# Projections and attention in one program: the projection pieces behind the fourth score of a step, the value block behind the second

### What does this kernel compute?

```python
def _L0_xattn_ref(x, cross_input, ...):        # x has been layer-normalised
    q = _heads(x @ Wq + bq); k = _heads(x @ Wk + bk); v = _heads(x @ Wv + bv)
    att = jnp.where(causal, einsum('bhqd,bhkd->bhqk', q, k) * scale, -inf)
    y = einsum('bhqk,bhkd->bhqd', softmax(att), v)
    qc = _heads(x @ Wcq + bcq)
    kc = _heads(cross_input @ Wck + bck); vc = _heads(cross_input @ Wcv + bcv)
    y = y + einsum('bhqk,bhkd->bhqd', softmax(einsum('bhqd,bhkd->bhqk', qc, kc) * scale), vc)
    return y @ Wp + bp
x = x + _L0_xattn_ref(_layernorm(x), ctx_512, ...)
x = x + _L0_ffn_ref(_layernorm(x), ...)        # router, best 2 of 8 experts
```

### Which lines change?

The program of the projections goes away. Attention's program begins with a front: all of batch 0, the normalised and transposed rows of all four batches and six jobs of batch 1, woven with the maxima of group 0. The other 42 jobs, 63 matmul chunks, are placed one chunk each behind the fourth score of steps 0, 2, 4, 6, 8 and 10 of the first eleven groups. A finished piece is copied by ScalarE, then split by GpSimd, then stored. The projections' tiles lie in the space of the expert weights and of `y_all`, so the weights load later. The weighting moves behind the second score, three banks rotate for scores where four did, and the transpose of the cross maxima moves from step 0 to step 1.

```diff
+    items = [("stats", 0), ("norm", 0), split_job(0, "kc", 0, 0), ("turn", 0, 0), ("turn", 0, 1),
+             split_job(0, "q", 0), split_job(0, "k", 0), ("stats", 1), split_job(0, "qc", 0), ("norm", 1),
...
+    beside = half_of_batch(0, 1)
+    for u in range(SELF_UNITS):
+        items.append(("max", u))
+        if u % 3 == 2:
+            items.append(beside.pop(0))
...
+FILL_STEPS = (0, 2, 4, 6, 8, 10)
+FILL_I = 3
+_places = [(n, step) for n in range(NG) for step in FILL_STEPS]
+_chunks = [(f, c) for f, job in enumerate(FILL) for c in range(chunks_of_job(job))]
+FILL_CHUNK = dict(zip(_places, _chunks))
...
-BANKS = 4
-ROWS_AT = {1: (0, GH - 1), 0: (KS + 4, 1)}
+BANKS = 3
+ROWS_AT = {1: (1, GH - 1), 0: (KS + 4, 1)}
...
# GpSimd
+            def split_fill(n, steps):
+                for step in steps:
+                    if (n, step) not in FILL_DONE:
+                        continue
+                    f = FILL_DONE[n, step]
+                    job, at = FILL[f], NF + f
+                    reached_apart(pool, fill_copied, f + 1, pool_passed)
+                    slot_free(pool, at, pool_passed)
+                    if job[0] == "split":
+                        hi, lo = parts[at % SLOTS][:, 0, :], parts[at % SLOTS][:, 1, :]
+                        pool.tensor_copy(rounded(hi), raw[f % RAWS][:, :]).then_inc(fill_step, 1)
+                        pool.wait_ge(fill_step, sum(j[0] == "split" for j in FILL[:f + 1]))
+                        pool.tensor_tensor(rounded(lo), raw[f % RAWS][:, :], hi, ALU.subtract).then_inc(fill_split, 1)
...
             def group(n, slot, k, prev, nxt):
                 reached_apart(pool, neg_split, n * 2 + 2, pool_passed)
                 mask_probs(n, 0)
+                split_fill(n, (0,))
+                mask_probs(n, 1)
                 send_rows(1, n, slot)
-                mask_probs(n, 1)
                 mask_probs(n, 2)
+                split_fill(n, (2,))
                 mask_probs(n, 3)
...
                 if nxt:
                     split_maxima(0, n + 1)
+                    split_fill(n, (4, 6))
                     send_rows(0, n + 1, 1 - slot)
+                    split_fill(n, (8,))
                     place_values(n + 1, 1 - slot, k + (slot == 1))
+                    split_fill(n, (10,))
                     split_maxima(1, n + 1)
...
# ScalarE
+                        if (step, i) == (step, GH - 1) and (n, step) in FILL_DONE:
+                            copy_fill(FILL_DONE[n, step])
...
# TensorE
+            def fill(f, c):
+                if c == 0:
+                    inputs_loaded(FILL[f])
+                    reached(pe, fill_copied, f)
+                ins = project(FILL[f], ps_fill, c)
+                if c == chunks_of_job(FILL[f]) - 1:
+                    ins.then_inc(fill_ready, 1)
...
-                    if i == GH - 1 and step >= LAG:
+                    if i == FILL_I and (n, step) in FILL_CHUNK:
+                        fill(*FILL_CHUNK[n, step])
+                    if i == 1 and step >= LAG:
                         weigh(n, step - LAG, slot)
-                    elif i == GH - 1 and prev:
+                    elif i == 1 and prev:
                         weigh(n - 1, STEPS - LAG + step, 1 - slot)
...
-        first_stacks = Stacks(ctx, nc, 0)
-        build_projections(nc, a, scr, first_stacks)
-        build_attention(nc, scr, first_stacks, y_all, (a, w_gate, w_down, experts_loaded))
+        build_attention(nc, a, scr, y_all, w_gate, w_down, experts_loaded)
```

More of the change, by code:

```diff
@@ L136, in rounded @@
     return t.bitcast(F32R)
[L139 to L146, removed]
@@ new lines, with split_job, value_job, chunks_of_job @@
+CHUNKS_OF_JOB = {"q": CH, "k": CH, "qc": CH, "kc": 1}
+def split_job(b, name, m, blk=0):
+    return ("split", b, name, m, blk)
+def value_job(b, tile):
+    return ("value", b, tile)
+def chunks_of_job(job):
+    if job[0] == "split":
+        return CHUNKS_OF_JOB[job[2]]
+    return 1 if job[2] >= KS else CH
+def half_of_batch(b, m):
+    jobs = [split_job(b, n, m) for n in ("q", "k", "qc")] + [split_job(b, "kc", m, blk) for blk in range(TC // T)]
+    return jobs + ([] if m else [value_job(b, t) for t in range(0, STEPS, 2)])
@@ new lines, in front_items @@
+def front_items():
+    items = [("stats", 0), ("norm", 0), split_job(0, "kc", 0, 0), ("turn", 0, 0), ("turn", 0, 1),
+             split_job(0, "q", 0), split_job(0, "k", 0), ("stats", 1), split_job(0, "qc", 0), ("norm", 1),
+             split_job(0, "kc", 0, 1), value_job(0, KS), ("turn", 1, 0), ("turn", 1, 1), value_job(0, 0),
+             ("load_self", 0), ("stats", 2), value_job(0, KS + 2), ("norm", 2), value_job(0, 2),
+             ("turn", 2, 0), ("turn", 2, 1), value_job(0, KS + 4), ("stats", 3), value_job(0, KS + 6), ("norm", 3),
+             ("turn", 3, 0), ("turn", 3, 1)]
+    beside = half_of_batch(0, 1)
[3 more added lines that the diff above has]
+            items.append(beside.pop(0))
+            if u == 5:
+                items.append(("load_cross", 0))
+    assert not beside
+    items += [("rows", 0, 0), ("load_ctx", 2), ("load_self", 1)]
+    beside = list(FRONT_OF_1)
+    for u in range(SELF_UNITS, 2 * SELF_UNITS):
+        items.append(("max", u))
+        if (u - SELF_UNITS) % 3 == 0:
+            items.append(beside.pop(0))
+            if u == SELF_UNITS + 6:
+                items.append(("load_cross", 1))
+    assert not beside
+    return items
@@ L419, with front_count, nth, needed_by @@
 ROWS = NSPLIT * GH * QT
+FRONT = front_items()
+FRONT_BANKED = [it for it in FRONT if it[0] in ("split", "value", "turn", "rows")]
+FRONT_AT = {it: at for at, it in enumerate(FRONT_BANKED)}
+FRONT_BANKS = 4
+def front_count(item):
+    return sum(it[0] != "rows" for it in FRONT_BANKED[:FRONT_AT[item] + 1])
+def nth(item):
+    return [it for it in FRONT_BANKED if it[0] == item[0]].index(item)
+FRONT_JOBS = [it for it in FRONT if it[0] in ("split", "value")]
+FILL = [job for b in range(B) for m in range(2) for job in half_of_batch(b, m) if job not in FRONT_JOBS]
+STAGED = FRONT_JOBS + FILL
+STAGED_AT = {job: at for at, job in enumerate(STAGED)}
+SLOTS = 4
+NF = len(FRONT_JOBS)
+RAWS = 2
+FILL_STEPS = (0, 2, 4, 6, 8, 10)
[3 more added lines that the diff above has]
+FILL_CHUNK = dict(zip(_places, _chunks))
+FILL_DONE = {place: f for place, (f, c) in FILL_CHUNK.items() if c == chunks_of_job(FILL[f]) - 1}
+FILL_GROUPS = max(n for n, step in FILL_CHUNK) + 1
+def needed_by(n, kind):
+    b, m = n // (H // GH), n % (H // GH) * GH * D // P
+    if kind == 0:
+        jobs = [split_job(b, "q", m), split_job(b, "k", m)]
+    else:
+        jobs = [j for j in half_of_batch(b, 0) if j[0] == "value"]
+        jobs += [split_job(b, "qc", m)] + [split_job(b, "kc", m, blk) for blk in range(TC // T)]
+    return max(STAGED_AT[j] for j in jobs)
+LAST_CTX = {b: max((j for j in STAGED if j[1] == b and (j[0] == "value" and j[2] >= KS or j[2] == "kc")),
+                   key=lambda j: STAGED_AT[j]) for b in range(B)}
+TOPK = 2
+HID = 512
+HC = HID // P
 PROBS = 3
 LAG = 2
-BANKS = 4
-ROWS_AT = {1: (0, GH - 1), 0: (KS + 4, 1)}
-BANK_JOBS = [("rows", 0, 0)]
+BANKS = 3
+ROWS_AT = {1: (1, GH - 1), 0: (KS + 4, 1)}
+BANK_JOBS = []
 for _n in range(NG):
@@ L515, in sem, with carve @@
             return ctx.enter_context(nc.semaphore(name))
-        stacks = [first_stacks, Stacks(ctx, nc, 1)]
+        def carve(t, at, n):
+            return t[:, at:at + n]
+        half = E // 2 * CH * 2 * HID
+        low = E // 2 * HC * C
+        x_in = [carve(w_gate, b * QT * C, QT * C).rearrange("p (j c) -> p j c", j=QT) for b in range(B)]
+        xn = [carve(w_gate, (B + i) * QT * C, QT * C).rearrange("p (j c) -> p j c", j=QT) for i in range(2)]
+        xnT = [carve(w_gate, (B + 2) * QT * C, CH * T).rearrange("p (c t) -> p c t", c=CH)]
+        for g in (12, 8):
+            xnT.append(y_all[:, g:g + 4, :, :].rearrange("p g q f -> p (g q f)").rearrange("p (c t) -> p c t", c=CH))
+        xnT.append(carve(w_gate, half, CH * T).rearrange("p (c t) -> p c t", c=CH))
+        parts = [carve(w_gate, half + (1 + i) * 2 * T, 2 * T).rearrange("p (s t) -> p s t", s=NSPLIT)
+                 for i in range(SLOTS)]
+        raw = [carve(w_gate, half + (1 + SLOTS) * 2 * T + i * T, T) for i in range(RAWS)]
+        ctx_in = [carve(w_gate, half + (2 + SLOTS + i) * 2 * T, TC) for i in range(2)]
+        assert (4 + SLOTS) * 2 * T <= half
+        w_in = {n: carve(w_down, low + i * CH * C, CH * C).rearrange("p (c n) -> p c n", c=CH)
+                for i, n in enumerate(("q", "k", "v", "qc"))}
+        wc_in = {n: carve(w_down, low + 4 * CH * C + i * C, C) for i, n in enumerate(("kc", "vc"))}
+        b_row = {n: carve(w_down, low + 4 * CH * C + (2 + i) * C, C) for i, n in enumerate(("v", "vc"))}
+        b_col = {n: sb(f"b_{n}", [P, CH]) for n in ("q", "k", "qc", "kc")}
+        stats = sb("stats_a", [P, QT, 6])
+        mean_var = [sb(f"mean_var_a{i}", [P, QT, 2]) for i in range(2)]
```

(269 more changed lines are left out.)

293 lines of the change are left out of this document (47 added, 246 removed).

### What did one profiled run look like?

How to read it: one execution, slowest core, us unless ns; L and a number is a source line. 1 busy time by engine, 2 the same in 40 slices (tenths; PEclk the granted TensorE clock), 3 DMA queues, 4 the chain that set the end, 5 groups by cost and what they waited for, 6 DMA issues and landing times. The chain is left out here.

```text
span 1043.9 us, 16800 instructions
## 1 busy us (share of the span) xinstructions
PE 927.1 (89%) x5163; PEld 488.9 (47%) x5164; DVE 632.1 (61%) x1269; ACT 473.5 (45%) x990; POOL 277.8 (27%) x496
## 2 busy tenths in 40 slices
PE   5999399999999999999999999967747999999994
PEld 3555254444444344444443444326744655656562
DVE  4763486778887887788877987505571233232331
ACT  2332025667666766676667766762201111111110
POOL 3000411221222122321232132203002545555452
PEclk9999556999999999999999999988557999999997
DMA  5998542533453335442544244005200222222221
GB/s 207 349 355 253 211 75 72 111 65 96 89 132 70 82 97 112 84 101 64 132 89 87 85 101 123 2 20 168 81 1 20 46 45 43 48 40 45 45 40 20
DMA packets 58672, 101.94 MB, mean 98 GB/s; under 512 B 11856, under 2 KB 33104, under 8 KB 57584
## 3 DMA queue, kind: packets, MB, share of 16 engines
q1 hardware_dynamic: 48848, 90.09, 31.2%
q0 software_dynamic: 9760, 11.05, 6.4%
HBM read 63.72 MB, written 36.83 MB: 96 GB/s over the span
## 5 line engine op out<-in xcount | busy, mean ns | idle before, releaser
L733 DVE TENSOR_REDUCE neg_max<-ps_max 128x1 f32<-128x512 f32 (+3 forms) x768 | 427.3, 616 | 89.5 <-PE ps_max L782 60.5
L709 ACT ACTIVATE probs<-ps_bank 128x512 f32<-128x512 f32 (+3 forms) x768 | 363.9, 552 | 167.8 <-PE ps_bank L814 85.9
L788 PE MATMUL ps_max<-k_cross,q_cross 48*128 48x512 f32 x512 | 213.8, 488 | 11.2 <-DVE neg_max L733 0.4
L830 PE MATMUL ps_sum<-probs,values 128*32 128x512 f32 (+3 forms) x1536 | 188.5, 564 | 0.1
L814 PE MATMUL ps_bank<-q_cross,k_cross 50*128 50x512 f32 x512 | 170.6, 443 | 0.0
L1495 PE MATMUL ps_gate<-w_gate,xT_e 128*128 x312 | 150.3, 605 | 1.1 <-ACT xT_e L1452 1.1
L814 PEld LDWEIGHTS ps_bank<-q_cross,k_cross 50*128 50x128 f32 x512 | 85.9, 188 | 90.1 <-ACT probs L709 68.9
L788 PEld LDWEIGHTS ps_max<-k_cross,q_cross 48*128 48x128 f32 x512 | 91.6, 193 | 76.4 <-DVE neg_max L733 68.8
L773 PE MATMUL ps_max<-k_self,q_self 48*128 48x128 f32 (+3 forms) x256 | 85.4, 396 | 25.1 <-POOL mask_q L607 18.7
L1455 ACT ACTIVATE gelu<-ps_gate 128x512 f32<-128x512 f32 x39 | 23.3, 598 | 181.8 <-PE ps_gate L1495 181.8
L1473 DVE TENSOR_SCALAR y_out<-ps_y,slot_weight 128x256 f32<-128x256 f32 x39 | 18.9, 484 | 125.8 <-PE ps_y L1511 125.8
(11 more groups left out here) (198 smaller groups left out, 941.6 us busy)
## 6 DMA issues: line engine op xcount, KB each, us to landing
k_cross<-scr_kc SPq DMA_DIRECT2D x96, 128.0 KB, 4.6
scr_kc<-parts SPq DMA_DIRECT2D x16, 512.0 KB, 6.2
w_gate<-in_gating_w SPq DMA_DIRECT2D x8, 1024.0 KB, 4.9
scr_v<-v_out SPq DMA_DIRECT2D x12, 512.0 KB, 5.6
q_self<-scr_q SPq DMA_DIRECT2D x96, 64.0 KB, 2.2
k_self<-scr_k SPq DMA_DIRECT2D x96, 64.0 KB, 2.2
q_cross<-scr_qc SPq DMA_DIRECT2D x96, 64.0 KB, 2.3
values_in<-scr_v SPq DMA_DIRECT2D x16, 384.0 KB, 6.2
```

The source lines that it names most:

```text
L709: act.activation(probs[step % PROBS][:, head_at(step, i), off:T], bank("score", n, step * GH + i)[:, off:T], ACT.Exp, scale=SCALE)\
L733: dve.tensor_reduce(neg_max[kind][:, c, at:at + 1], scores, AX.X, ALU.max, negate=True).then_inc(max_done, 1)
L788: pe.matmul(take_max_bank("unit", n, u, c)[:, :], rounded(q_cross[n % 2][rows, h % LH, t * P:(t + 1) * P]), rounded(k_cross[n % 2][rows, h ...
L830: ins = pe.matmul(ps_sum[h * VW:(h + 1) * VW, off:T], values[slot][:, step, h * VW:(h + 1) * VW], probs[step % PROBS][:, h, off:T], start= ...
```

### How fast was the old version?

| what | value |
|---|---|
| median of 3 runs | 1044.52 us (1042.57 to 1045.22) |
| the profiled execution: its own time, its span | 1045.62 us, 1043.9 us |
| busy: PE, DVE, ACT, POOL | 927.1, 632.1, 473.5, 277.8 us |
| last projection matmul ends, by the timeline | about 102 us |
| attention program: first matmul, last operation | 120.75 us, about 696 us |

### What was predicted before the run?

TensorE was taken to bound the kernel before and after the change. The terms summed as 1044.5 - 61 - 6 + 62 - 10 = 1029.5 us, forecast as 1030 us, 1006 to 1052 for 8 in 10.

### What happened to the run time?

Run time went up by 4.5%.

The changed kernel took 1092.88 us (median of 4 runs, 1083.82 to 1096.38) against 1044.87 us for the kernel before (4 runs, one more than in the table above): a ratio of 1.0451, 95% interval 1.038 to 1.052. It is slower. The profiled execution took 1090.52 us with a span of 1088.8 us.

The account below looks back on a forecast made before the run.

Parts of the forecast that it names:

- an earlier start of the groups: Front of attention: with most projections and the change of programs removed, groups start at 88 us instead of 149.55: -61 us.
- a better clock at their start: First four groups: about 6 of the 9 us lost to their start was low clock, and goes if TensorE stays busy: -6.
- the projection pieces: Attention groups: 63 projection chunks, six to a group, at about 1 us each on TensorE: +62 us.
- moves one step later: Cross maxima's transpose: its 0.81 us wait in every group is given back; part of about -10 us.
- gaps that the pieces fill: Attention groups: projection pieces fall partly into TensorE's remaining gaps; part of about -10 us.
- the strongest way to the other side: Fifth step: GpSimd splits pieces before shift rows; 1.7 us wait in 15 groups gives 1055 us; slower by over 0.3%: 0.20.
- VectorE and the trip through memory: Front: these pace what stays before the groups, whose start was estimated at 88 us.
- The 18.7 us stop of TensorE: Between projections and attention groups: TensorE was said to wait mostly for the first stacks, then for reductions, at half clock.
- The 9 us: First four groups before the change: 294.4 - 149.55 - 4 x 33.9 = 9 us lost to their start.

### Why was the prediction wrong?

The forecast was 1030 us, faster; 1092.9 us was measured. Its sum took 61 us for an earlier start of the groups and 6 us for a better clock at their start off the time, put 62 us on for the projection pieces, and took 10 us off again for the transpose that moves one step later and for gaps that the pieces fill.

**The main cause: shift rows that come too late, and the clock that falls behind the wait.** Moving the transpose of the cross maxima from step 0 to step 1 left 3.8 to 4.5 us, from the start of the second issue to the first cross score, for 8 KB transfers that took a median of 5.2 us among the loads of the next stacks. TensorE waited 22.6 us for them, in 14 groups, and all eight half-clock spells between 130 and 700 us began during such a wait or within 2 us of its end. With the transpose and the sending of the rows put back into step 0, and nothing else, the changed kernel took 1054.7 us: 38 us of the 48 us lost. The waits are 22.6 of that and the clock is most of the rest: in the six groups with spells of 10 us or longer, about 23 us go beyond an undisturbed group with as many pieces and its wait.

The step that failed is "moves one step later", booked as a gain of 0.81 us a group without asking how much room the transfer had: 7.3 us before, for a landing of 6.0. The forecast had named late rows as the strongest way to the other side, and priced the wait well (1.7 us in each of 15 groups, where a mean of 1.6 in 14 came), but gave no price for the clock and left it all out of the sum. It also blamed GpSimd, which must split the pieces first. The runs show the transpose in its place: GpSimd starts to send the rows 1.6 to 1.9 us after the transpose starts in the kernel before and 1.4 to 1.8 us after it in the changed one (groups 1 to 14), and three waits of 2.4 to 4.5 us, the longest, came in groups with no piece to split, whose self steps are shorter.

The clock mostly follows the wait in this trace. One group without pieces waited 3.55 us, spent 17 us at the lower of the two levels, 1.2 GHz, from 1.2 us before the end of the wait on, and took 41.7 us. With the rows early, undisturbed groups of the same kind took 33.7 us at 2.4 GHz. The changed kernel's window of that group (us, busy us and instructions of PE, PEld, DVE, ACT and POOL, then the granted clock, DMA share, GB/s):

```profile
544.00:585.40 41.40, 36.52 (x236) 15.50 (x234) 28.29 (x53) 24.06 (x52) 7.97 (x18) 0.79 0.39 97
```

"TensorE: Matmul & The Clock Gate" in the Trainium skill (Part 1, the HAM clock gate) says that a gate sets the clock by how busy the array has been and knows only a half and a full rate; on the two rates the trace agrees, with granted clocks of 0.5 and 1.0 and nothing between. The link of wait and clock is not strict: six of the 14 waits, of 0.4 to 1.7 us, were followed by no fall, and what decides it was not shown.

The length of the waits needed the late rows and the new place of the weighting together. Late rows alone in the kernel before made no difference to the time (1048.6 us, ratio 1.0013): they took 0.84 us off each undisturbed group and gave it back in 7.9 us of waits and a lower clock. With the weighting back behind the fourth score, the changed kernel waited 7.9 us instead of 22.6, since the weighting of step 1 no longer stood before the transpose; but each group with six pieces became 2.3 us longer, groups 0 to 14 together took 592.5 us where they had taken 592.1, and the kernel 1099.0 us. So this pairing is shown for the waits and not for the time.

**The last group, +15.9 us, was not in the sum.** The change takes one of four score banks for the projection pieces. In the last group no maxima fill the time, so scores and exponentials alternate, and with three banks TensorE waits for exponentials and loses the clock. Three banks alone in the kernel before took that group from 24.0 to 38.6 us in the profiled execution, and the kernel to 1059.5 us (ratio 1.0122). The prediction gave the lost bank no price.

**The front: 61 us were forecast, 40.3 came.** The groups started at 109.3 us, not 88. VectorE and the trip through memory were taken as the pace; but the front ran 56 us at half clock, and there a projection of four matmuls took 3.78 us. The changed kernel's timeline around one such piece among the cross maxima (`y_all`, `w_down` and `w_gate` name the space that the projections' tiles borrow):

```profile
77.66 3.78 PE L903 MATMUL ps_bank<-y_all,w_down 128*128 128x512 f32 x4
...
81.37 1.22 PE L866 MATMUL ps_max<-k_cross,q_cross 48*128 48x512 f32 x3
81.59 0.69 ACT L739 ACTIVATE w_gate<-ps_bank,b_k 128x512 fp32r<-128x512 f32 x1 [7.28 <-PE ps_bank L903]
82.31 0.75 DVE L802 SCALAR_TENSOR_TENSOR w_gate<-ps_bank,b_k,w_gate 128x512 fp32r<-128x512 f32 x1 [3.63 <-ACT w_gate L739]
```

VectorE waits 3.63 us for it, and 14.7 us over five such pieces. Loading the first cross stacks earlier gave 5 us and did not bring the clock back; that the weave itself keeps TensorE too thin for it is likely, but was not shown, and most of the missing 21 us stays open. The 18.7 us stop of TensorE ahead of the old attention program, which the prediction put down to the stacks, ends in the trace with GpSimd's masks, made after the change of programs.

Of the 6 us for the clock at the start of the groups, some 4 came: group 0 took 39.2 us before, 5.3 more than an undisturbed group, and 39.1 us after with six pieces in it, 1.7 more than an undisturbed group of that kind. The 9 us that the prediction read as lost by the first four groups include 2.5 us by which the transpose that it counted to stands inside its group; from start to start they lost 6.8.

**The pieces: 62 us were forecast, 40 came.** Six pieces cost 3.8 us a group at full clock, 0.63 us each and not 1; over ten and a half groups that is about 40 us. The gaps that the prediction booked apart are in that figure.

So moving the projections into the groups came out about even: 40 us gained ahead, about 40 paid inside. The forecast had nearly the same balance from two terms that were both some 20 us too large; that is luck. The loss is the late rows, 38 us, and the last group, 16 us, less the 6 us of the rest of the span, which was not followed up.

### What carries over to other kernels?

A transfer that nobody waits for is not free to move: set its landing time, as the traffic of that moment makes it, beside the room it has, before a step is taken from that room. Price a new wait on TensorE by the wait and by the matmuls that run at half clock behind it. And look at the one group that has less work than the others: a bank too few showed there first.

### What did the runs show of the hardware?

Transfers of 8 KB, from the start of an issue to its landing, took a median of 1.9 us late in a group; behind the loads of the next cross stacks and values, about 1.5 MB a group, those of the changed kernel took 4.7 to 8.3 us, and the slowest pair, with a megabyte of weights issued ahead of it too, let TensorE go on only 8.9 us after its first issue. TensorE did not need one long stop to lose its clock: in the last group with three banks it was busy 34.06 of 38.9 us, with no stop over 0.6 us inside it, and was granted 0.70; in the 15.7 us before the clock fell it was busy 12.92 us. With four banks, busy 23.39 of 24.1 us, it kept 1.00.
